# Two layers of cross-attention and experts: score terms stacked on the contraction, and the shared network moved out of the second attention's chain

## What was changed

First attention: a score block is one matmul in place of three. The contraction holds two heads x 16 for each of the three terms (96 rows) and the 6 rows of maxima. The keys are stacked once by VectorE and ScalarE; the queries are stacked for every block by copies from SBUF to SBUF that the sync queue issues once their unit is ready (13 to 16 DMAs a unit, double-buffered by unit); block borders move so that a block holds heads of one pair and a third. Some clears of operands on GpSimd are gone.

Second layer: the shared network's pieces for groups 0 and 1 leave the places between the router logits; they stand around the counting and between the first expert tiles. The top-two choice is made on the first two groups of tokens (8 tiles) and then the last two, where it was 12 tiles and then 4, and the first part is put earlier. One multiplication of the routing tables goes from VectorE to GpSimd, and an exponent on a dummy stands earlier on ScalarE. Filler matmuls are reduced.

```diff
+TRIO = 3 * NKEY
+TU = HU // 3
+FROM = [TRIO * (j // 2) + P * (j % 2) for j in range(NW)]
+QS = 3 * 2 * DH
+QM = QS + HU
...
+        q_st = sb("q_st", [QM, 2, NW, GW], f32r, a0)
...
+        k_st = sb("k_st", [QM, BATCH, TU, TRIO], f32r, a0)
...
+            cut = NT // 2 if r is r1 else NT - GT
+            return (slice(0, cut), slice(cut, NT))[k]
...
+            def stack(u):
+
+                if u >= 2:
+                    sp.wait_ge(s_mm, FIRST[u - 1])
+                for part, (q, ready) in enumerate(((q_hi, q_hs), (q_hi, q_hs), (q_lo, q_ls))):
+                    sp.wait_ge(ready, u + 1)
+                    for j in range(BLOCKS_OF[u]):
+                        h = FROM[j] // NKEY
+                        n = min(2, HEADS_OF[u] - h) * DH
+                        sp.dma_start(q_st[2 * DH * part:2 * DH * part + n, u % 2, j, :].bitcast(f32),
+                                     q[h * DH:h * DH + n, u % HG, :].bitcast(f32)).then_inc(qs_in[u % 2], 16)
+                h, n = HEADS_OF[u], BLOCKS_OF[u]
+                sp.wait_ge(mt_ok, u + 1)
+                for j in range(n):
+                    sp.dma_start(q_st[QS:QS + h, u % 2, j, :].bitcast(f32), q_hi[UK:UK + h, u % HG, :].bitcast(f32)).then_inc(qs_in[u % 2], 16)
+
+            stack(0)
+            stack(1)
+            for g in range(NG + 2):
+                if g < NG:
+                    stack(HG * g + 2)
+                if g >= 2:
+                    sp.wait_ge(nb["xn"], g - 1)
+                    sp.dma_start(rows(xn_d, g - 2), nb["x"][:, :, :]).then_inc(xn_st, 16)
+                    sp.dma_start(rows(xn_d, g - 2 + NG), nb["x"][:, :, :]).then_inc(xn_st, 16)
+                if g + 1 < NG:
+                    stack(HG * g + 3)
+                    stack(HG * g + 4)
...
-            link(g.memset(q_hi[UK:UM, :, :].bitcast(f32), 0.0))
-            link(g.memset(q_lo[UK:UM, :, :].bitcast(f32), 0.0))
-            link(g.memset(k_lo[UK:UM, :, :].bitcast(f32), 0.0))
-            link(g.memset(q_hi[P // 2:UK, HG - 1, :].bitcast(f32), 0.0))
-            g.memset(q_lo[P // 2:UK, HG - 1, :].bitcast(f32), 0.0).then_inc(const_ok, 1)
-            pool.wait_ge(const_ok, 4)
...
+            for h in range(NG):
+                ts = slice(h * GT, (h + 1) * GT)
+                pool.wait_ge(r1["tile"], at(r1, "tile") + h + 1)
+                for c in range(2):
+                    ins = g.tensor_tensor(oha[:, c, ts, 0:COLS], oh_a[:, c, ts, 0:COLS], b_tile(tok1[:, c, ts], COLS), ALU.mult)
+                ins.then_inc(r1["tok"], 1)
...
+            act.wait_ge(k_raw, 2)
+            for b in range(BATCH):
+                ins = copy(k_st[0:QS, b, :, :], kraw3[:, b:b + 1, :].to_broadcast([QS, TU, TRIO]))
+            ins.then_inc(kv_hi, 1)
...
+            s.activation(warm[:, :], zpad[:, :], ACT.Exp)
...
-            gate_shared(0)
-            shared_hi(0)
+            exponents(r1, 0)
             copy_logits1(2)
-            exponents(r1, 0)
             normed_hi(3)
             copy_logits1(3)
             exponents(r1, 1)
             for g in range(NG):
                 scaled(g)
+            gate_shared(0)
+            shared_hi(0)
             gate_shared(1)
...
-            sub(k_lo[0:UK, :, :], kraw[:, :, :], k_hi[0:UK, :, :])
+            dve.wait_ge(kv_hi, 2)
+            lo = slice(2 * DH, 4 * DH)
+            for b in range(BATCH):
+                sub(k_st[lo, b, :, :], kraw3[lo, b:b + 1, :].to_broadcast([2 * DH, TU, TRIO]), k_st[lo, b, :, :])
...
-                    link(ins)
-                    for c in range(2):
-                        v.tensor_tensor(oha[:, c, ts, 0:COLS], oh_a[:, c, ts, 0:COLS], b_tile(tok1[:, c, ts], COLS), ALU.mult)
+                    ins.then_inc(r["tile"], 1)
...
-            gated(0)
+            dve.wait_ge(lg_ok, NG + 2)
+            exceed(r1, 0)
             normed_lo(2)
             normalise1(3)
-            shared_lo(0)
+            choose(r1, 0, (0,))
             keep_logits1(2)
-            dve.wait_ge(lg_ok, 2 * NG - 1)
-            exceed(r1, 0)
             normed_lo(3)
-            choose(r1, 0)
+            choose(r1, 0, (1,))
             keep_logits1(3)
             dve.wait_ge(lg_ok, 2 * NG)
             exceed(r1, 1)
             choose(r1, 1)
             place(1, r1)
+            gated(0)
             tables(1, r1)
+            shared_lo(0)
             gated(1)
-            add_shared(0)
...
-                    pe.wait_ge(q_ls, u + 1)
-                    pe.wait_ge(mt_ok, u + 1)
-                out, cols = ps[0:w, b % 2, :], slice(P * j, P * j + w)
-                mm(out, k_hi[:, bt, cols], q_hi[:, u % HG, :], True, False)
-                mm(out, k_lo[:, bt, cols], q_hi[:, u % HG, :], False, False)
-                mm(out, k_hi[:, bt, cols], q_lo[:, u % HG, :], False, True).then_inc(s_mm, 1)
+                    pe.wait_ge(qs_in[u % 2], stacked(u))
+                mm(ps[0:w, b % 2, :], k_st[:, bt, j // 2, P * (j % 2):P * (j % 2) + w], q_st[:, u % 2, j, :], True, True
+                   ).then_inc(s_mm, 1)
...
-            idle_products1(66)
+            idle_products1(56)
...
             values1(3)
             logits1(1)
             logits_back(1, 1, 7)
-            shared(0, 0)
             turn_normed1(2)
-            shared(0, 1)
             logits1(2)
             logits_back(1, 2, 7)
             turn_normed1(3)
-            shared_down(0, 0)
             logits1(3)
             logits_back(1, 3, 7)
+            count(r1, 6, 0)
+            shared(0, 0)
+            count(r1, 6, 1)
+            shared(0, 1)
+            invert(r1, 1, 6)
             shared(1, 0)
-            count(r1, 6, 0)
-            shared_down(0, 1)
-            count(r1, 6, 1)
             shared(1, 1)
-            invert(r1, 1, 6)
```

More of the change, by code:

```diff
@@ L109, in build_program @@
         upperb = sb("upperb", [P, P], bf16)
-        nege = sb("nege", [HU, UW])
-        bd = sb("bd", [UK, UW])
         rowm = sb("rowm", [P, NW, HU])
@@ L196, in build_program @@
         wc_hi, wc_lo = sb("wc_hi", [UK, HG, D], f32r, a0), sb("wc_lo", [UK, HG, D], f32r, a0)
-        q_hi, q_lo = sb("q_hi", [UM, HG, GW], f32r, a0), sb("q_lo", [UM, HG, GW], f32r, a0)
-        p32 = sb("p32", [P, 3, GW], f32, a0)
-        p_hi, p_lo = sb("p_hi", [P, 4, GW], f32r, a0), sb("p_lo", [P, 4, GW], f32r, a0)
+        q_hi, q_lo = sb("q_hi", [UM, HG, GW], f32r, a0), sb("q_lo", [UK, HG, GW], f32r, a0)
+        q_st = sb("q_st", [QM, 2, NW, GW], f32r, a0)
         top_t = sb("top_t", [P, 2, GT, HU], f32, a0)
@@ L205, in build_program @@
         a32 = sb("a32", [UK, 2, GW], f32, a0)
-        k_hi, k_lo = sb("k_hi", [UM, BATCH, UW], f32r, a0), sb("k_lo", [UM, BATCH, UW], f32r, a0)
+        k_hi = sb("k_hi", [UK, BATCH, UW], f32r, a0)
+        k_st = sb("k_st", [QM, BATCH, TU, TRIO], f32r, a0)
         v_hi, v_lo = sb("v_hi", [P, BATCH, NW, UM], f32r, a0), sb("v_lo", [P, BATCH, NW, UM], f32r, a0)
@@ L213, in build_program @@
         kraw = sb("kraw", [UK, BATCH, UW], f32, early)
+        kraw3 = sb("kraw3", [QS, BATCH, TRIO], f32, early)
+        nege, bd = sb("nege", [HU, UW], f32, early), sb("bd", [UK, UW], f32, early)
+        even, even3, pair3 = sb("even", [UK, 1], f32, early), sb("even3", [UK, TRIO], f32, early), sb("pair3", [UK, TRIO], f32, early)
         vraw = sb("vraw", [P, BATCH, NW, UM], f32, early)
         early.close()
+        p32 = sb("p32", [P, 3, GW], f32, a0)
+        p_hi, p_lo = sb("p_hi", [P, 4, GW], f32r, a0), sb("p_lo", [P, 4, GW], f32r, a0)
         a_lo = sb("a_lo", [UK, 2, HG, GW], f32r, a0)
@@ L279, in build_program @@
         pool_ch, dve_ch = sem("pool_ch"), sem("dve_ch")
-        wk_ok, ctx_ok, k_mm, v_mm, k_raw, v_raw, kv_hi, kv_lo = (sem(n) for n in (
-            "wk_ok", "ctx_ok", "k_mm", "v_mm", "k_raw", "v_raw", "kv_hi", "kv_lo"))
+        wk_ok, ctx_ok, k_mm, k_raw, kv_hi, kv_lo = (sem(n) for n in (
+            "wk_ok", "ctx_ok", "k_mm", "k_raw", "kv_hi", "kv_lo"))
         ws0_hi, ws0_lo = sem("ws0_hi"), sem("ws0_lo")
+        qs_in = [sem(f"qs_in{p}") for p in range(2)]
         kp_mm, kp_sb, g_mm, v1_mm, vg_hi, vg_lo = (sem(n) for n in (
@@ L343, in mm3x, with chosen @@
             return last
-        def chosen(k):
-            return (slice(0, NT - GT), slice(NT - GT, NT))[k]
+        def chosen(r, k):
+            cut = NT // 2 if r is r1 else NT - GT
+            return (slice(0, cut), slice(cut, NT))[k]
         def width(u, j):
-            return min(P, HEADS_OF[u] * NKEY - P * j)
+            return min((P, TRIO - P)[j % 2], HEADS_OF[u] * NKEY - FROM[j])
         def group(t, g):
@@ L429, in build_program, with stacked @@
                 turns_w += [(t + 1, 2), (t + 1, 3)] + ([(t + 1, 4), (t + 1, 5)] if SPAN[t + 1] == 2 else [])
+        def stacked(u):
+            return 16 * 4 * sum(BLOCKS_OF[u % 2:u + 1:2])
         def parted(t, b):
@@ L573, in _ @@
             g.memset(mhalf[:, :], -0.5).then_inc(ident_ok, 1)
+            g.memset(even3[:, NKEY:P], 0.0)
```

(120 more changed lines are left out.)

## The program it belongs to

```python
x = x + L0_xattn(layernorm(x), ctx)    # 16 heads of 16; k and v are shared by all heads
#   c = concat([ctx, ctx]);  k, v = split(c @ w_kv)
#   softmax(q @ k.T / 4) @ v, then @ w_concat
x = x + L0_ffn(layernorm(x))           # 8 experts, top 2, 256 -> 1024 -> 256, silu(gate) * up
x = x + L1_xattn(layernorm(x), ctx)    # one head of 256, biases
x = x + L1_ffn(layernorm(x))           # 8 experts, top 2, 256 -> 256 -> 256, rows scaled by their score
#   and a shared network on every token: hs = silu(xt @ w1s) * (xt @ w3s);  out = hs @ w2s
```

## The kernel as it stood

| what | value |
|---|---|
| time, median of 3 runs | 863.86 us (863.39 to 864.37) |
| the profiled execution: its own time; its span | 865.02 us; 863.3 us |
| busy: TensorE, VectorE, ScalarE, GpSimd | 768.9, 597.7, 497.0, 295.7 us |
| mean granted TensorE clock | 0.955 |
| chain that ended last, largest shares | PE 54%, DVE 17%, issue 9%, POOL 8%, ACT 6%, DMA 6% |
| 512 KB store of normalised rows (xn_d), issue to landing | 3.5 us |

### Profiler output for the unedited kernel

One profiled execution on the slowest core, in us unless ns is written; L12 is line 12 of the kernel. 1 busy time (PEld: TensorE's weight loads), 2 busy tenths in 40 slices (PEclk: granted clock), 3 DMA queues, 4 the chain that ended last, 5 costly groups with the idle time before them and its releaser, 6 DMA issues.

```text
span 863.3 us, 14192 instructions
## 1 busy us (share of the span) xinstructions
PE 768.9 (89%) x5047; PEld 667.6 (77%) x5047; DVE 597.7 (69%) x1071; ACT 497.0 (58%) x858; POOL 295.7 (34%) x294
## 2 busy tenths in 40 slices
PE   3899999997799999999999999998878757998984
PEld 3566776675699999899999999997756547887974
DVE  4766555265587868786868868875678686777746
ACT  1366465421466767676757767675173565766740
POOL 7266455510203132222312122221241016777540
PEclk9999999989699999999999999999997878999997
DMA  5000011011476766785857776762600077888737
GB/s 168 1 1 0 1 50 39 11 50 49 162 259 203 231 243 221 255 289 181 274 196 251 231 258 208 269 195 98 201 2 0 1 239 219 256 263 254 239 128 245
DMA packets 56550, 139.02 MB, mean 161 GB/s; under 512 B 6945, under 2 KB 25762, under 8 KB 56482
## 3 DMA queue, kind: packets, MB, share of 16 engines
q1 hardware_dynamic: 48994, 117.67, 41.2%
q0 software_dynamic: 7488, 20.46, 7.6%
HBM read 117.39 MB, written 20.71 MB: 160 GB/s over the span
## 4 chain that ended last, share of the span: by engine, by line
PE 54%; DVE 17%; issue 9%; POOL 8%; ACT 6%; DMA 6%; SPq 1%; POOLq 0%; DVEq 0%; ACTq 0%
PE ps L326 49%; DVE w_lo L1152 6%; POOL p_lo L658 5%; DMA wr<-in_w1gu 4%; ACT w_hi L754 3%; PE ps L2160 1%; DVE h_lo L1152 1%; POOL a_lo L637 1%; PE ps L2116 1%; DMA wr<-y_d 1%; PE ps L2254 1%; DVE t_lo_a L1152 1%; DVE st_a L1597 0%; DVE hf L1525 0%; DMA xnb<-xm_d,gat 0%
## 5 line engine op out<-in xcount | busy, mean ns | idle before, releaser
L1152 DVE TENSOR_TENSOR w_lo<-wr,w_hi 128x1024 fp32r<-128x1024 f32 (+2 forms) x193 | 221.5, 1161 | 57.2 <-ACT w_hi L754 56.4
L754 ACT ACTIVATE w_hi<-wr 128x1024 fp32r<-128x1024 f32 (+2 forms) x193 | 192.1, 1000 | 24.2 <-DMA wr<-in_w1gu 19.0
L326 PE MATMUL ps<-xe_hi,w_hi 128*128 128x256 f32 x600 | 173.3, 289 | 3.3 <-DVE xe_lo L1152 1.4
L326 PE MATMUL ps<-xe_lo,w_hi 128*128 128x256 f32 x600 | 170.9, 285 | 0.0
L326 PE MATMUL ps<-xe_hi,w_lo 128*128 128x256 f32 x600 | 170.8, 285 | 0.0
L679 POOL DMA_INDIRECT y_d<-ye,sca x39 | 43.4, 1113 | 276.8 <-ACT ye L913 272.2
L326 PE MATMUL ps<-w_hi,h_hi 128*128 128x256 f32 x422 | 125.8, 298 | 10.7 <-DVE h_lo L1152 9.6
L326 PEld LDWEIGHTS ps<-xe_hi,w_hi 128*128 128x128 f32 x600 | 116.2, 194 | 6.5 <-DVE xe_lo L1152 4.0
L326 PE MATMUL ps<-w_lo,h_hi 128*128 128x256 f32 x422 | 120.5, 286 | 0.0
L326 PE MATMUL ps<-w_hi,h_lo 128*128 128x256 f32 x422 | 120.3, 285 | 0.0
L326 PEld LDWEIGHTS ps<-xe_hi,w_lo 128*128 128x128 f32 x600 | 116.2, 194 | 0.0
(11 more groups left out here) (334 smaller groups left out, 1564.0 us busy)
## 6 DMA issues: line engine op xcount, KB each, us to landing
wr<-in_w SPq DMA_DIRECT2D x144, 512.0 KB, 4.4
wr<-in_w1gu SPq DMA_DIRECT2D x24, 512.0 KB, 4.9
wr<-in_w1d SPq DMA_DIRECT2D x24, 256.0 KB, 3.5
xn_d<-xnb SPq DMA_DIRECT2D x8, 512.0 KB, 3.5
wr<-y_d SPq DMA_DIRECT2D x8, 512.0 KB, 7.7
x_all<-in_x SPq DMA_DIRECT2D x4, 512.0 KB, 5.8
xm_d<-xnb SPq DMA_DIRECT2D x4, 512.0 KB, 4.1
xnb<-y_d SPq DMA_DIRECT2D x4, 512.0 KB, 5.5
```

The costliest lines, as they stand in the source:

```text
L326: return nc.tensor.matmul(out, w, x, start=start, stop=stop, skip_group_check=True)
L754: return s.activation(o, i, ACT.Copy)
L1152: return v.tensor_tensor(o, a, b, ALU.subtract)
```

## On the chip

Change in run time: +2.4%.

The kernel after the change takes 884.12 us (median, 880.95 to 888.61) against 863.62 us: the ratio is 1.0241, 95% interval 1.0216 to 1.0265. It is slower by about 20 us where 22 us less were forecast. The profiled execution has a span of 885.4 us and a mean granted clock of 0.93, against 863.3 us and 0.955.

The account below looks back on a forecast made before the run. The prediction took TensorE to pace the first attention's blocks; about 14 us saved there and 8 us in the second layer make 22 us, so 863.9 - 22 = 842 us, range 828 to 855 us.

Parts of the forecast that it names:

- TensorE paces the blocks: First attention: TensorE, busy 29.25 of 30 us, sets the pace; 88 fewer matmuls free 22 us, about 14 of them gained.
- the DMA wait and the passage through the other engines: First attention: first scores waiting for copied maxima, and ScalarE, GpSimd, TensorE setting some blocks, take 8 of 22 us.
- a first stacking copy: Start of the first attention: this copy before the first block and fewer clears about cancel.
- The rival that the prediction named: First attention: 12 units each wait 3.5 us for stacking copies, 42 us; kernel about 876 us; chance of slower 0.05.
- The second layer's gain: Second layer: 7 + 2 + 2 - 3 = 8 us saved.
- the moved shared pieces: Second layer: shared(0, 0) and shared(0, 1), 12 matmuls each, leave the chain with VectorE's gate work, saving some 7 us.
- the earlier choice: Second layer: the first top-two choice, 4.2 us of VectorE, can run under the attention; 2 us counted.
- The multiplication: Second layer routing: multiplications moved to GpSimd give up to 2 us in four steps of 0.56 us.
- Fit: Second layer routing: TensorE is busy only 15.46 of 30 us, so the two moved shared pieces fit there.
- for which 3 us had been set down: Second layer: shared down products, two of them new among the expert tiles, cost about 3 us.

## Review

### Why the prediction was wrong

**The main cause.** Forecast were 842 us, measured 884.1 against 863.6. The removed matmuls gave nothing back, and the stacking that replaced them stood on the path. With 88 score matmuls taken out of the kernel before and nothing else changed, the time went from 862.4 to 865.0 us, 0.4% slower. With the same matmuls gone and the stacking of keys and queries put in, that is with only the first attention's part of the change, it was 875.8 us against 863.9. So the stacking costs 9 to 11 us (by the ratios to the kernel before, or by the medians). The second layer's part costs 4 to 5 us by itself, at 868.4 us. The last 3.5 us appear only with both parts in; their cause is open.

**The failed step: "TensorE paces the blocks", from which 14 of 22 us were to come back.** It was read from a busy share of 29.25 us in 30, and matmul durations that overlap count waits inside the pipeline as busy. The prediction saw that overlap when it priced a matmul at 0.25 instead of 0.395 us, and did not carry it to the busy share. By the distances between their starts in the timeline (0.23 us for 512 columns, 0.12 us for 256, 0.11 for 128), the matmuls of a group of 11 blocks fill some 34 of its 38.5 us, an estimate. The pace was set by a round of dependencies, as far as the traces show it: scores to ScalarE's exponents, GpSimd's subtraction and a copy behind it in order, and back to TensorE, which waits for that copy. Without 22 matmuls, a group in steady state took 37.6 to 37.8 us instead of 38.5, whether the stacking copies were there or not. Of 22 times 0.25 us, or 5.5 us, 0.7 to 0.9 came back; with one score product a block, 2.1 us more of the group were idle time of TensorE, and a granted clock of 0.95 instead of 1.00 took up to 1.9 us (0.05 of 37.7), an estimate.

**The clock took a part of it.** In the trace of the kernel before the granted clock is 1.00 from 0 to 180 us. With one product a block, TensorE idled 1.29 us where it had idled 0.39, the next 16 transposes took 3.6 instead of 2.1 us, and from 150 to 180 us the mean granted clock was 0.61, which is mostly the lower level of 1.2 GHz. The last ten blocks took 33.2 us, where the unchanged attention took 29.5 to 31.1 in three traces. The Trainium skill, "TensorE: Matmul & The Clock Gate", section "Part 1: The HAM clock gate", says that "the default state is throttled, and activity releases the throttle"; the traces agree. The prediction had no term for it. That trace is of an execution of 870.0 us, near the slow end of ten. The six quickest of them (861.4 to 866.1 us) had mean clocks of 0.941 to 0.948 over the whole kernel, still below the 0.951 to 0.965 of the kernel before, and none was quicker than its quickest, 859.9 us. No run held the clock fixed, so how much of the loss is the clock's stays an estimate.

**The stacking was mis-sized.** The prediction put the DMA wait and the passage through the other engines together at 8 us, and set it off against a gain that did not exist. It also let "a first stacking copy" cancel against fewer clears. With the attention's part alone, 12.5 us were lost by the first exponent of the second group, and the kernel's span ended 10.6 us later than before. Of these, 6.1 us were lost before the first exponent. Fewer clears let TensorE begin the first query projection 2.5 us sooner. But VectorE took up the first queries 5.5 us after ScalarE had rounded them, where it had done so after 0.1 us: the stacked keys and the work behind them stood first in its order, and the keys waited for ScalarE. So the first maxima were in place 3.0 us later; and from the maxima to the first score it took 4.4 us instead of 1.1, for four issues of copies and a landing. One copy holds the sync queue for 0.59 us (32 rows) or 0.66 us (6 rows), and 16 make a unit. The other 6.5 us were lost in the first group, of which 5.1 came back in a kernel that stops copying after two units; its whole time was no shorter, at 878.6 us, with a granted clock of 0.70 instead of 0.89 from 150 to 180 us. That the keys cost the first unit this much is read from the trace; no run took them out alone.

The queue itself shows directly: issuing 12 copies ahead of the first maxima delayed the first exponent by another 5.2 us. The Trainium skill, "DMA: Bandwidth & Descriptors", in its table of where the fixed cost goes (section "Anatomy of one DMA — SWDGE (gpsimd) path"), gives about 50 ns for the sequencer's dispatch on the gpsimd path. No run here issues these copies from GpSimd; on the sync queue the measured 0.59 us is what counts. The rival that the prediction named, a wait for the stacking copies in each unit and 876 us, had the right mechanism in part, and the attention's part alone took that time, but this is luck: it assumed twelve waits of 3.5 us against 22 us of gain and 8 us from the second layer; in fact there were 7 waits with 15 us in all, and no gain.

**The second layer's gain had the right sign and about half the size.** Forecast were 7 us from the moved shared pieces, 2 from the earlier choice and 2 from the multiplication, 11 in all up to the gather. With the second layer's part alone, the last router logits came 6.3 us sooner, the counting began 5.6 us sooner and the gather 6.2 us sooner, measured from the end of the first experts. So the moved pieces gave nearly all of it, and the earlier choice nothing that shows. The multiplication moved to GpSimd gave next to nothing: VectorE's 512-wide comparison beside it went from 684 to 838 ns on average, so its four steps were nearly as long as with the multiplication in them (2.2 against 2.3 us). The Trainium skill, "GPSIMD Engine Reference", section "Specifications", has the two engines share their SBUF interfaces for VectorE instructions with two SBUF inputs; that agrees.

**"Fit" was the other failed step there.** TensorE's 15.46 busy us of 30 in the routing were taken as room. The room lies before the tables; the shared products of group 1 need results that are ready only after them. So 24 matmuls ran between the routing and the first tile. In the kernel after, the run of 40 with those of the routing took 11.6 us, mostly at half speed, and ScalarE rounded the first weights only behind it; with the second layer's part alone it is the same. There, by the first silu of the second experts the 6.2 us were gone (0.6 us later than before), and by the last it was 4.3 us later, for which 3 us had been set down. That is read from the traces; a reordering that freed the first tile brought its silu forward and made the kernel 8 us slower, because TensorE then stood 6.2 us before the shared down products.

### What to carry to other kernels

Before pricing work taken from an engine that looks full, take that work out alone and time it: a busy share near 100% on TensorE can hold overlapped latency, and work inside a round of dependencies may only be filling a wait and keeping the clock up. Check where on the path the preparation of a new operand stands, not only its transfer: here the splitting of the stacked keys held up the first unit, by the trace, about as much as the copies did. Price a small DMA by what it holds its queue for, multiplied by how many stand between a result and its reader, beside its landing. When a piece moves out of an in-order chain, look for the engine that now stands behind it at the new place.

### What the hardware showed that was not expected

- A copy from SBUF to SBUF of 32 rows of 2 KB held the sync queue 0.59 us, one of 6 rows 0.66 us.
- Less work went with a lower clock: with 88 matmuls less, the granted clock was 0.61 from 150 to 180 us in the one execution that was traced, where it had been 1.00. In four other traces with as many matmuls gone it was 0.70 once and 0.89 three times, and in two others with the unchanged attention 0.94 and 1.00.
- A 128x512 comparison on VectorE took 935 ns (median; mean 839) instead of 684 ns beside GpSimd's multiplications of 128x160 blocks; GpSimd took 864 ns (median) for one that had taken VectorE 322 ns.
